# One joint set of activation tables for logarithm and exponential, loaded by name

### What does this kernel compute?

```python
def l2norm(t):
    return t / jnp.clip(jnp.linalg.norm(t, axis=-1, keepdims=True), 1e-12)
...
            q = l2norm(q) * qs
            k = l2norm(k) * ksc
            q, k = rotary_xpos(q, k)
            o = local_attention(q, k, v)
```

```python
            dt = jax.nn.softplus(jnp.einsum('blr,re->ble', dt_r, dt_proj_w) + dt_proj_b)
            A = -jnp.exp(A_log)
            def step(h, inp):
                x_t, dt_t, B_t, C_t = inp
                dA = jnp.exp(dt_t[..., None] * A)
                h = dA * h + dt_t[..., None] * B_t[:, None, :] * x_t[..., None]
                y = jnp.einsum('ben,bn->be', h, C_t)
                return (h, y)
```

### Which lines change?

Two instructions are added: each unit of the local attention loads the table set `natural_log_exp_and_others` by name right after its first square, and each unit of the scan loads it right ahead of the softplus exponential. The third piece of the diff is in the meter that the builder uses to lay out the order of the pieces; there the new instruction has a cost of zero. Nothing else is changed.

```diff
@@ -1100,6 +1100,9 @@
             act.activation(rn[:, HB * k:HB * (k + 1), :], rn[:, HB * k:HB * (k + 1), :], ACT.Exp, scale=-0.5).then_inc(*s.up("rn_ready"))
 
         for n in range(C):
+            if n == 1:
+
+                act.preload_act_table_set("natural_log_exp_and_others")
             if n >= 1:
                 yield from log(n - 1)
             if n == HB + 1:
@@ -3032,6 +3037,9 @@
+    def preload_act_table_set(self, name):
+        self.log.append(("work", 0.0))
+
```

### What does the profiler show before the change?

The page is one execution under the profiler, slowest core; times in us unless marked ns, Lnnn a source line. Parts: engine busy times, 40 slices in busy tenths (PEclk is TensorE's granted clock), DMA queues, the critical chain, the costliest instruction groups (busy, mean ns, idle before and its releaser), DMA issues. The chain is left out here.

```text
span 2351.2 us, 31000 instructions
## 1 busy us (share of the span) xinstructions
PE 1899.7 (81%) x11181; PEld 1074.3 (46%) x11186; DVE 1656.8 (70%) x3766; ACT 1021.0 (43%) x1648; POOL 605.2 (26%) x528
## 2 busy tenths in 40 slices
PE   4788888889788989999997677668885766699983
PEld 2444554536363333577775555545332322334321
DVE  6665848665678878644457988984479988976546
ACT  1226646464743635633332232232354446335562
POOL 0002324242331010000002633520146534631100
PEclk8888999989997777999998778766877877789955
DMA  4001213030402000000000000000000000000000
GB/s 168 1 0 47 58 31 74 10 95 1 103 2 93 1 1 1 23 1 1 1 1 10 1 1 1 1 1 1 0 1 0 0 0 0 0 1 1 1 5 14
DMA packets 19224, 44.32 MB, mean 19 GB/s; under 512 B 5323, under 2 KB 7935, under 8 KB 18047
## 3 DMA queue, kind: packets, MB, share of 16 engines
q1 hardware_dynamic: 19071, 42.33, 6.4%
HBM read 17.15 MB, written 1.05 MB: 8 GB/s over the span
## 5 line engine op out<-in xcount | busy, mean ns | idle before, releaser
L2440 POOL TENSOR_TENSOR l_attn_lane_u<-l_attn_lane_xp,l_attn_lane_bn 128x512 f32<-128x512 f32 x128 | 177.2, 1412 | 192.4 <-ACT l_attn_lane_bn L2411 152.3
L2358 PE MATMUL lane_banks<-l_attn_lane_hc,base 128*128 128x512 f32 x256 | 165.7, 764 | 58.3 <-DVE l_attn_lane_hc L2498 58.2
L2489 DVE TENSOR_TENSOR_SCAN l_attn_lane_h<-l_attn_lane_da,l_attn_lane_u 128x512 f32<-128x512 f32 x128 | 188.5, 1508 | 11.3 <-ACT l_attn_lane_da L2419 8.0
L604 POOL TENSOR_SCALAR lane_next_rstd<-lane_next_mv 128x4 f32<-128x4 f32 x48 | 12.2, 253 | 697.3 <-DVE lane_next_mv L581 697.2
L1728 ACT ACTIVATE l_ffn_lane_hT<-lane_banks,weights 128x512 f32<-128x512 f32 x128 | 87.9, 687 | 145.1 <-PE lane_banks L1682 144.5
L1774 DVE SCALAR_TENSOR_TENSOR l_ffn_lane_eo<-lane_banks,l_ffn_lane_sel,l_ffn_lane_eo 128x128 f32<-128x128 f32 x224 | 63.0, 344 | 101.4 <-PE lane_banks L1704 100.8
L1704 PEld LDWEIGHTS lane_banks<-weights,l_ffn_lane_hT 128*128 128x128 f32 x1024 | 119.8, 192 | 15.9 <-issue 12.2
L1526 ACT ACTIVATE l_attn_lane_ex<-lane_banks 128x512 f32<-128x512 f32 x160 | 84.1, 667 | 98.3 <-PE lane_banks L1440 97.6
L1704 PE MATMUL lane_banks<-weights,l_ffn_lane_hT 128*128 128x128 f32 x1024 | 122.8, 276 | 0.9 <-DVE l_ffn_lane_eo L1774 0.9
L2358 PEld LDWEIGHTS lane_banks<-l_attn_lane_hc,base 128*128 128x128 f32 x256 | 56.6, 238 | 131.9 <-DVE l_attn_lane_hc L2498 87.8
L2037 POOL TENSOR_TENSOR l_attn_lane_qb<-l_attn_lane_qT,base 128x512 f32<-128x512 f32 x64 | 87.8, 1382 | 97.8 <-PE lane_banks L1939 84.3
(11 more groups left out here) (525 smaller groups left out, 4685.5 us busy)
## 6 DMA issues: line engine op xcount, KB each, us to landing
f_attn_lane_vb<-f_attn_lane_work SPq DMA_DIRECT2D x192, 64.0 KB, 2.0
weights<-packed SPq DMA_DIRECT2D x1, 4564.5 KB, 13.4
f_attn_lane_work<-f_attn_lane_work SPq DMA_DIRECT2D x64, 64.0 KB, 2.0
f_attn_lane_vb<-f_attn_lane_va SPq DMA_DIRECT2D x8, 512.0 KB, 4.5
f_attn_lane_vb<-f_attn_lane_va SPq DMA_DIRECT2D x8, 384.0 KB, 5.9
weights<-packed SPq DMA_DIRECT2D x1, 2320.0 KB, 8.6
weights<-packed SPq DMA_DIRECT2D x1, 2091.0 KB, 14.1
weights<-packed SPq DMA_DIRECT2D x1, 1263.0 KB, 5.4
```

The costliest lines, as they stand in the source:

```text
L2358: pe.matmul(ps(2 + c), w("ident"), hc[:, c, :], start=(n == 1), stop=(n == NS)).then_inc(*s.up("state_added"))
L2440: g.tensor_tensor(u[:, i % 3, :], dtx[:, c, :], bn[:, n % 2, :], ALU.mult).then_inc(*s.up("u_ready"))
L2489: v.tensor_tensor_scan(h[:, c, :], da[:, i % 3, :], u[:, i % 3, :], 0.0, ALU.mult, ALU.add).then_inc(*s.up("scanned"))
```

### How fast was the old version?

| | |
|---|---|
| time, median of 3 runs (lowest to highest) | 2348.35 us (2347.89 to 2351.34) |
| profiled execution, its own time | 2353.02 us |
| its span in the trace | 2351.2 us |
| mean granted TensorE clock, share of full speed | 0.843 |
| TensorE matmul (PE) busy | 1899.7 us, 81% |
| VectorE (DVE) busy | 1656.8 us, 70% |
| ScalarE (ACT) busy | 1021.0 us, 43% |
| GpSimd (POOL) busy | 605.2 us, 26% |

### What was predicted before the run?

The prediction took ScalarE with its table loads to bound the local attention, TensorE next; 26 us there plus 2.5 us in the scan make 28.5 us, from 2348.35 to about 2320 us, range 2308 to 2333 us.

### What happened to the run time?

About level: a run takes 0.29% less time than it did.

| | before | after |
|---|---|---|
| time, median of 9 runs (lowest to highest) | 2351.34 us (2347.89 to 2352.78) | 2343.77 us (2340.63 to 2345.68) |
| ratio, 95% interval | | 0.9971 (0.9963 to 0.998) |
| profiled execution, its own time (span) | 2353.02 us (2351.2) | 2340.63 us (2338.9) |
| mean granted TensorE clock | 0.843 | 0.846 |
| ScalarE busy | 1021.0 us | 981.0 us |

The medians lie 7.6 us apart where 28.5 us were forecast. The two profiled executions happen to lie 12.4 us apart, so what is read from this pair of traces is a little larger than the change in the medians.

The account below looks back on a forecast made before the run.

Parts of the forecast that it names:

- Which loads go: Local attention: 33 table loads become one per unit; scan: eight go, four named ones come; 1.283 us each.
- The floor of the stretch: Local attention, 30 us stretch: without 9.0 us of loads ScalarE needs 17.6 us, so TensorE's 21.48 us become the floor.
- its ceiling of four times 8.5 us: Local attention, four pairs of units: at most 8.5 us gained a pair; 6.5 us counted, 26 us for four pairs.
- The softplus: Third layer's scan stage: four loads fewer net, 5.1 us; VectorE's scans cover part, so 2.5 us gain counted.
- The way to the other side: Whole kernel: named loads spare no automatic ones, twelve loads add 15.4 us, about 2364 us; chance of slower 0.02.

### Why was the prediction wrong?

**The main cause.** The change gained 7.6 us (ratio 0.9971) where 28.5 us were forecast, because ScalarE's table loads were not the only limit of the local attention: right behind them lay SyncE's transfers. For the rotation of its rows SyncE issues four transfers for each of the 16 chunks of a pair of units, at 0.59 us median each, 38 to 41 us of issue time in spans of 44.8 to 53.2 us before and 43.9 to 49.4 us after. With two transfers of 64 rows instead of four of 32 (the same bytes, without the crossing of the neighbouring 32-row blocks) the same change of the loads was worth 32.6 us, 2349.33 to 2316.69 us. Half the transfers without the change of the loads gained nothing that could be measured (ratio 0.9996, 0.9987 to 1.0006). One reserve is left: with fewer issues the last rows of a chunk also land sooner, and the runs don't part this from the pace of the issues. The even 2.53 us from add to add on GpSimd, with SyncE issuing without a break there, speaks for the pace: it is the time of four issues.

**Which loads go.** The prediction counted 33 loads in the local attention down to one a unit, eight in all, and four fewer net in the scan, together 29 fewer. That was right but for one: 30 loads went, and ScalarE was 40 us less busy. Each load lasts 1283 ns in the traces. The Trainium skill, "ScalarE: Activation LUTs", section "What ACT_TABLE_LOAD costs", gives the same 1283 ns and adds a drain of about 1380 ns to every switch; no drain shows here: the load ahead of the softplus exponential delayed VectorE's next step by 1.42 us in all.

**The floor of the stretch.** The prediction took a stretch of 30 us of the local attention, with ScalarE busy 26.62 us and TensorE 21.48 us. It said that without the loads TensorE's 21.48 us would be the floor, so that 8.5 us a pair of units was the most there could be and 6.5 us likely, 26 us for the four pairs. This is the step that failed. The stretch itself did shrink, from 30 to 20 us, more than the 8.5 us. But the last large exponential, 11.3 us earlier (249.44 to 238.10 us), was followed by a wait that had not been there, and the first exponential of the scores was only 6.5 us earlier (258.51 to 252.01 us), 1.8 us of it an earlier entry into the stage. The chain was ScalarE behind TensorE for 3.32 us, TensorE behind VectorE for 3.12 us, and VectorE behind the transfers. Just ahead of that step VectorE waited only 0.38 us for one, since the rest of the 3.12 us it was busy with earlier steps of its own; but it had waited so all along, 15.0 us in 16 waits over the four pairs, for 3.7 us in 5 waits before. Over four pairs 10.8 us (with the local attention's loads alone) to 14.1 us (with the whole change) came out in the profiled executions, not 26. What the prediction said of ScalarE was not too much: with half the transfers the loads were worth 32.6 us, close to its ceiling of four times 8.5 us. What it lacked was the second limit. The forecast looked at the busy shares of the compute engines; SyncE's queue is not among these, and GpSimd, 14.33 us busy in the 30 us, looked free while its adds started one every 2.53 us.

**The granted clock as the cause.** Over the stage it is not: in the first 50 us of the local attention it was 0.90 after and 0.84 before, and 1.00 and 0.97 in the next 50 us. In the first pair it made the new wait dearer, though: after TensorE had stood idle for 3.12 us, its next six matmuls ran at 1.2 GHz (granted clock 0.50) and took 5.49 us, where six of the same kind took 2.74 us before, at 2.4 GHz (1.00).

**The softplus.** For the scan's softplus the prediction counted four loads less, 5.1 us, and half of it kept, 2.5 us. This term failed too: the sign was wrong. With the softplus loads alone the kernel took 2352.99 us, ratio 1.001 (1.0001 to 1.0019); without them, and the rest of the change kept, 2340.39 us, ratio 0.995. Before the change no load stood ahead of the softplus exponential, since the other lane's exponentials had left their set in place; the loads stood ahead of the logarithm and ahead of the scan's next exponential. The change moves one load in front of the exponential, and VectorE, which works through a fixed order, waits 1.42 us longer there with the other lane's scans queued up behind. The time that ScalarE saves later is spent waiting for VectorE: its idle time ahead of the scan's 128 exponentials rose from 20.2 to 31.1 us. With the same number of loads, but the named one behind the exponential, VectorE's wait was back to what it had been, and the kernel took 2331.05 us, ratio 0.9919, about 5 us of it by a higher granted clock near the end of the scan. So the place of the load cost, not the set.

**The way to the other side.** The prediction saw named loads that spare no automatic ones, 15.4 us slower. That did not happen: no automatic load is left ahead of the logarithms.

### What carries over to other kernels?

When a loop has one engine near saturation, ask for each other engine and queue in it how evenly its instructions are spaced, not only how busy it is: an even spacing with a transfer at the end of each wait can be a second limit, and then taking the first away gains only the distance between the two. It could be read here before the change: 38 us of issues in the first pair's 44.8 us. Count the transfer issues of the queue as work, here 0.59 us each. A table load should be put where the engine that waits for the result has something else to do; counting loads without their place gave the wrong sign here.

### What did the runs show of the hardware?

- A transfer of 32 rows (64 KB) took 0.590 us median of SyncE's queue to issue and one of 64 rows (128 KB) 0.597 us, and they landed 2.0 and 2.3 us after the issue: between these two sizes the queue's time goes with the number of transfers, not with their bytes. The Trainium skill, "DMA: Bandwidth & Descriptors", section "Issuing engines are not separate DMA queues", calls the time to initiate a transfer usually small relative to the transfer. Here it was more than a quarter of the time to landing, and four of them with the gaps between them make up the 2.53 us from add to add.
- TensorE's granted clock fell near the end of the scan in the kernel before, in the kernel after and with the local attention's loads alone (0.79 in 40 us; a pair of matmul passes went from 1.13 us at 2.4 GHz to 2.08 us at 1.2 GHz in the kernel after). It stayed at 0.95 in the same work when the softplus load was moved behind the exponential, which made about 5 us of that kernel's gain in its profiled execution. What kept the clock up was not tried.
